# Batch 6 joins the batches with a merged matrix, and the merge is formed from W - c and 2c times the mask

**Profiler page.** How to read it: one execution, slowest core, us unless ns; L and a number is a source line. 1 busy time by engine, 2 the same in 40 slices (tenths; PEclk the granted TensorE clock), 3 DMA queues, 4 the chain that set the end, 5 groups by cost and what they waited for, 6 DMA issues and landing times.

```text
span 206.7 us, 2517 instructions
## 1 busy us (share of the span) xinstructions
PE 200.9 (97%) x896; PEld 164.6 (80%) x896; DVE 154.0 (75%) x172; ACT 107.0 (52%) x146; POOL 72.3 (35%) x69
## 2 busy tenths in 40 slices
PE   7899999999999999999999999999999999999994
PEld 5478889888888888888888888887886888888882
DVE  0656598989998764565939399489999994879931
ACT  3603238566867782565475445358358656346000
POOL 2223554053076025249961997590600000000000
PEclk9999999999999999999999999999999999999999
DMA  5999998470731039441203112100000000000252
GB/s 146 390 355 413 361 281 285 119 263 34 231 125 51 0 113 442 209 128 76 89 16 128 75 57 75 74 0 2 2 0 3 0 0 0 0 3 0 101 224 80
DMA packets 8940, 25.59 MB, mean 124 GB/s; under 512 B 1120, under 2 KB 1376, under 8 KB 8800
## 3 DMA queue, kind: packets, MB, share of 16 engines
q1 hardware_dynamic: 8496, 24.78, 33.7%
q10 hardware_dynamic: 432, 0.66, 0.9%
HBM read 23.33 MB, written 2.10 MB: 123 GB/s over the span
## 4 chain that ended last, share of the span: by engine, by line
PE 92%; DMA 3%; DVE 3%; issue 1%; DVEq 0%; ACT 0%; ACTq 0%
PE q L1100 74%; DMA w<-w_dram 3%; PE q L1115 3%; PE q L1109 3%; PE q L1128 3%; PE q L1129 3%; PE q L1112 3%; PE q L1158 2%; DVE af_lo L881 1%; DVE t L898 1%; PE q L1143 1%; PE q L1147 1%; PE q L1142 1%; DVEq L24 0%; ACT w_hi L444 0%
## 5 line engine op out<-in xcount | busy, mean ns | idle before, releaser
L1100 PE MATMUL q<-ft_hi,w_hi 128*128 128x512 f32 x110 | 34.0, 390 | 0.0
L1100 PE MATMUL q<-ft_hi,w_lo 128*128 128x512 f32 x110 | 33.9, 389 | 0.0
L1100 PE MATMUL q<-ft_lo,w_hi 128*128 128x512 f32 x110 | 33.9, 389 | 0.0
L827 DVE TENSOR_TENSOR w_lo<-s_raw,w_hi 128x1280 fp32r<-128x1280 f32 x11 | 18.7, 1703 | 8.3 <-ACT w_hi L510 8.3
L1100 PEld LDWEIGHTS q<-ft_hi,w_hi 128*128 128x128 f32 x110 | 20.6, 188 | 4.6 <-ACT u L515 0.4
L1100 PEld LDWEIGHTS q<-ft_hi,w_lo 128*128 128x128 f32 x110 | 20.7, 188 | 4.3
L1100 PEld LDWEIGHTS q<-ft_lo,w_hi 128*128 128x128 f32 x110 | 20.7, 188 | 4.3
L333 POOL TENSOR_TENSOR s_raw<-s_raw 128x256 f32<-128x256 f32 x11 | 11.5, 1046 | 29.9 <-DMA s_raw<-gate_up_dram 29.9
L510 ACT CAST w_hi<-s_raw 128x1280 fp32r<-128x1280 f32 x11 | 14.0, 1269 | 12.7 <-PE q L1100 10.8
L1100 PE MATMUL q<-af_lo,df_hi 128*128 128x512 f32 x70 | 19.6, 391 | 0.5 <-DVE af_lo L881 0.5
L1100 PE MATMUL q<-af_hi,df_lo 128*128 128x512 f32 x70 | 19.5, 389 | 0.0
(11 more groups left out here) (118 smaller groups left out, 409.1 us busy)
## 6 DMA issues: line engine op xcount, KB each, us to landing
mask<-mask_dram SPq DMA_DIRECT2D x16, 512.0 KB, 7.9
s_raw<-gate_up_dram SPq DMA_DIRECT2D x11, 512.0 KB, 3.4
g_raw<-gate_up_dram SPq DMA_DIRECT2D x11, 256.0 KB, 2.9
d_raw<-down_dram SPq DMA_DIRECT2D x1, 2816.0 KB, 9.6
xT<-xT_dram SPq DMA_DIRECT2D x8, 256.0 KB, 6.5
yT_dram<-y SPq DMA_DIRECT2D x7, 256.0 KB, 2.1
w<-w_dram ACTq DMA_DIRECT2D x2, 256.0 KB, 5.0
w<-w_dram SPq DMA_DIRECT2D x2, 256.0 KB, 5.8
```

What stands on the lines that cost most here:

```text
L827: nc.vector.tensor_tensor(w5_lo[:, c % 2, :, :, :], s_raw[c % 2][:, 3:8, :, :], w5_hi[:, c % 2, :, :, :].bitcast(f32), ALU.subtract).then_ ...
L1100: return nc.tensor.matmul(out, stationary, moving, start=start, stop=True, skip_group_check=True)
```

**Timings so far.**

- median of three runs: 209.48 us
- the profiled execution's own time: 208.5 us
- its span in the trace: 206.7 us
- TensorE busy: 200.9 us (97%), 896 matmuls
- VectorE busy: 154.0 us (75%)
- ScalarE busy: 107.0 us (52%)
- GpSimd busy: 72.3 us (35%)

**Reference program.**

```python
# x (8, 128, 512), W (512, 512), mask (8, 512, 512) int32, coeff (8,), b (512,)
h = einsum('bsi,oi->bso', x, W) + b
h = h + einsum('bsi,bio->bso', x, 2 * mask - 1) * coeff[:, None, None]
up, gate = h @ W_up.T, silu(h @ W_gate.T)        # F = 1376
y = x + (gate * up) @ W_down.T
```

**Modification.** Batch 6 is projected with `project(6)` (12 matmuls) and not with `project_w(6)` and `project_sign(6)` (20). For batches 5, 6 and 7 the matrix W + c(2 mask - 1) is formed as (W - c) + 2c mask: ScalarE writes W - c to a buffer of its own, and VectorE multiplies the integer mask by 2c and adds, so that the signs of 5, 6 and 7 are not formed. Two small tiles hold -c and 2c. The low part of W moves to another place in memory. The lists of calls of all engines, and the order of the loads, are new.

```diff
-M_TYPE = (5, 7)
+M_TYPE = (5, 6, 7)
+LESS_C = (5, 6, 7)
...
-        w_lo = at("w_lo", [P, KT, D], o_raw + 8192, f32r)
+        w_lo = at("w_lo", [P, KT, D], o_ft + 8192, f32r)
...
+            def less_c(b, i):                       
+                a.wait_ge(s_coeff, 2)
+                for k in (2 * i, 2 * i + 1):
+                    a.wait_ge(s_w_in[k], 16)
+                if b - 2 in M_TYPE or b - 2 >= BH:
+                    a.wait_ge(s_h, b - 1)
+                nc.scalar.activation(w_less[b % 2][:, 2 * i:2 * i + 2, :], w[:, 2 * i:2 * i + 2, :], ACT.Identity,
+                                     bias=neg_c[:, b:b + 1]).then_inc(s_sg[b % 2][i], 1)
...
+            def scale_coeff():                      # VectorE
+                v.wait_ge(s_coeff_in, 16)
+                nc.vector.tensor_scalar(neg_c[:, :], coeff[:, :], -1.0, None, ALU.mult).then_inc(s_coeff, 1)
+                nc.vector.tensor_scalar(two_c[:, :], coeff[:, :], 2.0, None, ALU.mult).then_inc(s_coeff, 1)
...
             def make_m(b, i):
                 v.wait_ge(s_sg[b % 2][i], nth(b))
+                if b in LESS_C:
+                    v.wait_ge(s_mask_in[MASK_SLOT[b]][i], 16 * turn(b))
+                    tiles = mask_of(b)[:, 2 * i:2 * i + 2, :]
+                    nc.vector.scalar_tensor_tensor(
+                        out=tiles.bitcast(f32), in0=tiles, scalar=two_c[:, b:b + 1],
+                        in1=w_less[b % 2][:, 2 * i:2 * i + 2, :], op0=ALU.mult,
+                        op1=ALU.add).then_inc(s_m[b % 2][i], 1)
+                    return
...
             load_x(0)                               # the order of the loads, its head
+            load_x(1)
             load_w(2)
             load_w(3)
-            load_x(1)
+            load_gate(1)
+            load_bias()
             load_x(2)
+            load_mask(0)
+            load_mask(1)
             load_gate(0)
-            load_mask(0)
-            load_bias()
             load_coeff()
-            load_mask(1)
+            load_x(3)
             load_x(4)
-            load_x(3)
             load_mask(2)
             load_mask(3)
+            load_x(5)
             load_mask(4)
             load_mask(5)
...
             split_w(0)                              # ScalarE, the head of its list
+            split_x(1)
             split_w(1)
             split_w(2)
             split_w(3)
-            split_x(1)
...
             make_m(5, 0)                            # VectorE
+            add_bias(4)
+            make_m(5, 1)
             split_hT(3)
-            add_bias(4)
             add_sign(4)
-            make_m(5, 1)
-            split_x(5)
+            gate_lo(2)
             m_low(5, 0)
-            gate_lo(2)
+            make_m(6, 0)
+            make_m(6, 1)
             m_low(5, 1)
+            m_low(6, 0)
+            m_low(6, 1)
             split_x(6)
+            gate_lo(3)
             t_sums(4)
...
             transpose_h(3)                          # TensorE
+            project_sign(4)
             p1_early(0)
-            project_sign(4)
+            p1_early(1)
             p1_late(0)
-            p1_early(1)
+            p1_late(1)
+            p1(2)
+            p2(0)
             transpose_h(4)
-            p1_late(1)
-            p2(0)
+            p2(1)
             project(5)
-            p1(2)
-            p2(1)
             p1(3)
-            project_w(6)
+            project(6)
             p2(2)
             p1(4)
             transpose_h(5)
-            project_sign(6)
             p2(3)
...
             p3(10)
+            down_first(0, 2)
+            down_first(1, 1)
             down_first(0, 3)
-            down_first(1, 1)
+            down_first(0, 4)
             down_first(1, 2)
-            down_first(0, 4)
             down_first(1, 3)
             down_first(1, 4)
             down(1, 0)
```

More of the change, by code:

```diff
@@ L67, in build @@
         m_hi = [at(f"m_hi{s}", [P, KT, D], o_raw + 16384 * s, f32r) for s in range(2)]
+        w_less = [at(f"w_less{s}", [P, KT, D], o_raw + 16384 * s) for s in range(2)]
         m_lo = [at(f"m_lo{s}", [P, KT, D], o_raw + 16384 * s + 8192, f32r) for s in range(2)]
@@ L263, in _ @@
             load_mask(7)
-            load_x(7)
             load_gate(5)
+            load_raw(0)
             load_gate(6)
-            load_raw(1)
             load_gate(7)
-            load_raw(0)
             load_gate(8)
             load_gate(9)
+            load_raw(1)
             load_gate(10)
             load_raw(2)
+            load_down()
             load_raw(3)
-            load_down()
             load_raw(4)
@@ L375, in _ @@
             make_sign(3, 1)
+            gate_lo(1)
             make_sign(4, 1)
[L377 to L382, removed]
+            s3(0)
             s1(0)
             s2(0)
-            s3(0)
             s1(1)
+            s4(0)
+            s1(2)
             s2(1)
-            s4(0)
             s4(1)
+            s2(2)
             s3(1)
-            s1(2)
             s3(2)
+            s4(2)
             s1(3)
+            s2(3)
             s3(3)
-            s2(2)
-            s4(2)
-            s2(3)
             s4(3)
+            s3(4)
             s1(4)
@@ L401, in _ @@
             s4(4)
-            s3(4)
-            ds(0)
-            s3(5)
             s1(5)
             s2(5)
+            s3(5)
             s4(5)
+            s3(6)
             s1(6)
             s2(6)
-            s3(6)
             s4(6)
-            s3(7)
+            ds(0)
             s1(7)
             s2(7)
+            s3(7)
+            s4(7)
             s1(8)
-            s4(7)
+            s3(8)
             s2(8)
+            s4(8)
             ds(1)
-            s3(8)
-            s4(8)
-            s3(9)
             s1(9)
@@ L424, in _ @@
             s4(9)
-            s3(10)
+            s3(9)
+            ds(2)
             s1(10)
             s2(10)
-            ds(2)
+            s3(10)
             s4(10)
@@ L597, in _ @@
             split_w(3)
-            split_x(1)
             split_x(2)
+            gate_hi(0)
+            less_c(5, 0)
             split_x(3)
+            less_c(5, 1)
+            split_hT(0)
             split_x(4)
-            gate_hi(0)
-            split_hT(0)
+            gate_hi(1)
             split_hT(1)
+            split_x(5)
             split_hT(2)
             split_hT(3)
-            gate_hi(1)
+            gate_hi(2)
             m_high(5, 0)
+            less_c(6, 0)
+            less_c(6, 1)
             keep_p1(0)
-            split_x(5)
-            gate_hi(2)
-            take_hT(4)
+            keep_p1(1)
             m_high(5, 1)
+            m_high(6, 0)
+            m_high(6, 1)
             gate_hi(3)
             split_x(6)
-            keep_p1(1)
             gate_hi(4)
+            keep_p1(2)
+            take_hT(4)
+            less_c(7, 0)
+            silu_a(0)
+            less_c(7, 1)
+            keep_p1(3)
             t_high(4)
-            silu_a(0)
-            keep_p1(2)
-            keep_p1(3)
             silu_a(1)
@@ L624, in _ @@
             m_high(7, 0)
+            silu_a(2)
             take_hT(5)
-            split_x(7)
+            keep_p1(4)
             m_high(7, 1)
-            keep_p1(4)
-            silu_a(2)
             gate_hi(6)
-            t_high(5)
             keep_p1(5)
             silu_a(3)
+            split_x(7)
             gate_hi(7)
+            t_high(5)
+            keep_p1(6)
+            silu_a(4)
+            gate_hi(8)
             take_hT(6)
-            silu_a(4)
+            keep_p1(7)
             silu_a(5)
-            keep_p1(6)
-            gate_hi(8)
-            keep_p1(7)
+            gate_hi(9)
             t_high(6)
+            silu_a(6)
             weights_hi(0)
-            gate_hi(9)
-            silu_a(6)
             take_hT(7)
+            keep_p1(8)
             gate_hi(10)
+            keep_p1(9)
+            t_high(7)
             silu_a(7)
-            keep_p1(8)
-            keep_p1(9)
+            seed(0)
             keep_p1(10)
-            t_high(7)
             silu_a(8)
-            seed(0)
+            take_u2(0)
+            silu_a(9)
+            take_u4(0)
             weights_hi(1)
-            silu_a(9)
             silu_a(10)
-            take_u2(0)
             seed(1)
-            take_u4(0)
+            weights_hi(2)
             take_u2(1)
-            weights_hi(2)
-            take_u4(1)
             gate_b(0)
             seed(2)
+            take_u4(1)
+            af0_hi(0)
+            take_u2(2)
             weights_hi(3)
-            take_u2(2)
-            dform_hi(0)
             take_u4(2)
@@ L670, in _ @@
             seed(3)
+            weights_hi(4)
             take_u2(3)
-            weights_hi(4)
             gate_b(2)
+            af0_hi(1)
             take_u4(3)
-            af0_hi(0)
             seed(4)
+            dform_hi(0)
+            weights_hi(5)
             take_u2(4)
@@ L690, in _ @@
             gate_b(5)
```

(200 more changed lines are left out.)

16 lines of the change are left out of this document (8 added, 8 removed).

**Predicted.** TensorE was taken to bound the kernel, busy 200.9 of 206.7 us. The terms summed as 209.5 - 1.8 + 0.3 + 0.5 - 0.4 = 208.1 us; the prediction was 208.0 us, range 206.7 to 209.9.

**Outcome.** Change in run time: -1.0%.

The kernel after takes 206.73 us in the median of 4 runs (205.83 to 207.03), the kernel before 209.07 us in the median of its 4 (208.61 to 209.57). The ratio is 0.990, 95% interval 0.9873 to 0.9926. A later set of runs of the same two kernels on another chip gave 207.03 against 208.6 us, ratio 0.9901 (0.9863 to 0.994). The profiled execution after took 206.88 us with a span of 205.1 us, 1.6 us less than the one before.

The account below looks back on a forecast made before the run.

Parts of the forecast that it names:

- the main term: TensorE, batch 6's projection: the sign pass's eight matmuls go, worth 8 x 0.227 = 1.8 us, not the listed 3.1 us.
- The step that VectorE's added work would fit: VectorE, 35 to 50 us: some 3.5 us more work, yet batch 6's low half ready some 4 us before TensorE asks.
- The strongest way to the other side: VectorE delays low parts of gate weights 3 and 4; TensorE stalls some 3.5 us, kernel 211.2 us; chance of slower 0.17.
- The loss over the first 30 us: Start: x of batch 1 loads and is cast ahead of W's last pieces, delaying W's cast; about 0.7 us, counted 0.5.
- The small new waits: TensorE, expected with the merge's work moved to the engines beside it: about 0.3 us more.
- the step that gave ScalarE room for its six passes: ScalarE takes six passes of about 1.05 us and has the room for them.
- The end: Near the end, one more first-down-product piece ahead of the 0.5 us wait on a low part gives back about 0.4 us.

**Why the prediction was right, and where its steps missed.**

I forecast 208.0 us with a range of 206.7 to 209.9 us, and faster as the likeliest; the kernel went from 209.07 to 206.73 us, ratio 0.990. The direction and the main term were right, and the gain was larger than the 1.4 us I gave; 206.73 us lies only just inside the lower end of the range.

**The main cause is the eight matmuls that batch 6 no longer needs.** I priced them at 0.227 us each by the distance between starts, 1.8 us, and not at their listed 389 ns. The stretch of TensorE from batch 6's projection to the end of the gate work shrank by 1.80 us, and with eight throwaway matmuls put into the same projection of the changed kernel it grew by 1.81 us and the kernel took 208.45 us, ratio 0.9981 to the kernel before against 0.990. So the matmuls are about 1.7 us of the gain by these ratios (0.8% of 209, each ratio known to some 0.2 or 0.3%, and taken in different sets of runs), and all else nets some 0.4 us. The Trainium skill, in "TensorE: Matmul & The Clock Gate", section "Back-to-back issue gap", has about 216 ns for the isolated gap of a matmul of 512 columns and about 131 ns for a sustained stream of weight load and matmul. Eight matmuls would be 1.73 us by the first figure and 1.05 us by the second, as estimates from that page; this trace shows 227 ns for these float32r pairs at a granted clock of 1.0 (2.4 GHz), which is near the first and far from the second, and the measurement decides.

**The step that VectorE's added work would fit was right in size.** I expected batch 6's low half some 4 us before it is asked for; it was done at 42.75 us and asked for at 46.96 us, and TensorE was busy 5.00 of each 5 us from 35 to 50 us. I had added 3.5 us to VectorE; over the whole kernel its busy time rose by 1.6 us (154.0 to 155.6 us), in part because other passes became shorter: the low parts of the t sums by 1.4 us in total, those of the gate chunks by 0.6 us.

**But why it fits was missing.** I took W - c as six more passes of 1.05 us for which ScalarE had room, and the loss of GpSimd's signs as a side effect. With the signs formed in place on GpSimd again, and all three batches still merged, the changed kernel took 208.52 us, ratio 0.9988: the new formation is as necessary to the gain as the matmuls are. Without it VectorE waited up to 1.39 us for a sign pass, and its low-part pass beside one took 2.06 us where 1.22 us is normal, so a gate low part came 2.9 us later and TensorE waited 1.5 us. The Trainium skill's page "SBUF — State Buffer", section "Who interferes with whom", says that a VectorE instruction with two SBUF inputs contends with a GpSimd instruction that reads SBUF; the 2.06 us against 1.22 us agree with that. In that run's rows the gate low part is 2.9 us late, 2.1 us of it from longer passes and 0.8 us from the later merge; how the 1.8 us of the whole kernel divide between the two was not measured.

**The strongest way to the other side was the right danger.** I gave 211.2 us if VectorE's low parts came late. In the changed kernel they do not. But with the merge put alone into the kernel before, its signs on GpSimd and only the calls next to it moved, the time was 211.97 us, against 208.77 us of the kernel before beside it, with 4.0 us of TensorE waits from 40 to 60 us, mostly on VectorE's low parts. The new orders of calls and loads, which the forecast did not price, are worth more here than the matmuls (some 3.4 us): with them, and the signs still on GpSimd, the merged form took 208.52 us. Which of the moved calls count was not tried.

**The loss over the first 30 us, forecast at +0.5 us, was wrong in its reason.** Its size came out by luck: TensorE reached the transposes of batch 3 0.53 us later. I expected the cast of W's pieces to come later, because x of batch 1 loads ahead of them. That wait became shorter: the second piece's matmul started at 7.10 us, where it had been 7.83 us, and TensorE was 0.24 us ahead at 15 us. The loss came elsewhere. The cast of x of batch 3 stood behind the first W - c pass of 1.16 us, which itself waited 0.22 us for the coefficients, whose 4 KB landed 10.2 us after issue, queued behind masks and x. That cost 0.7 us at 20 us. Yet exchanging those two calls gave nothing, 207.06 us against 207.03 us: TensorE was 0.67 us sooner at 21 us and then waited 1.03 us at 35 us, behind the landing of batch 5's mask.

**The small new waits, forecast at 0.3 us, were 0.45 us, and not where I looked for them.** I expected them from VectorE's added work. They lie between the transposes of batch 3 and batch 6's projection, and none is on batch 6's matrix. The largest share, some 0.24 us at 37.75 us, is ScalarE's: TensorE waited for a copy of gate chunk 0 that stood behind the two W - c passes of batch 6. So the step that gave ScalarE room for its six passes missed too: they took 1.15 us each and not 1.05 us, and ScalarE was busy for the whole of 35 to 40 us.

**The end, forecast at 0.4 us back, was mis-sized:** it gave 0.7 us. One more piece of the first down product now stands ahead of the low part that the second one waits for. The wait of 0.5 us on that low part went, and with it the slow restart of the matmuls behind it (1.79 us from the first pass to the second before, 1.14 us after). With that piece moved back to its old, earlier place, the wait of 0.50 us was back; that run also had a wait of 1.2 us of its own making, so its 209.31 us do not size the term.

By the traces the shifts of TensorE, stretch by stretch, add up to -0.24 + 0.77 + 0.45 - 1.80 - 0.09 - 0.71 = -1.62 us, the difference between the two profiled executions. The medians of the first set differ by 2.3 us and those of the later set by 1.6 us, and the interval of the first ratio reaches from 1.5 to 2.7 us. Whether the unprofiled runs gain more than the 1.6 us of the traces is therefore open.

**What to carry to other kernels.**

Where TensorE is full, price a removed matmul by the distance between starts, and take it at that price only if the engines beside it can deliver the operands: the same eight matmuls were worth -1.8 us with the new formation and its order, and were buried under 4.0 us of waits without them. The order of the calls counts as much as their number. An algebraic rewrite that drops a pass between a late load and its consumer, and takes GpSimd away from beside VectorE's two-input passes, can be worth as much as the matmuls it makes room for. Ask too what the engine that takes the work over delays by it: ScalarE's new passes held up a cast at 20 us and a copy at 37 us. Before repairing a wait near the start, look for the next load that sets a later point: 0.67 us gained ahead of a mask's landing was all lost at it.

**What the runs showed of the hardware that was not expected.**

A VectorE subtraction of 128 x 1024 with both inputs in SBUF took 1.22 us alone and 2.06 us with a GpSimd pass of 1.24 us beside it; the low part of a batch's t sums, 128 x 1280, took 2.31 and 2.03 us in the kernel before at the two places where a GpSimd pass ran beside it and 1.49 and 1.50 us at the other two, and 1.48 us all four times in the kernel after, where GpSimd was idle at those times. A load of 4 KB took 10.2 us from issue to landing when it stood in one queue behind loads of 256 to 512 KB that ran at some 400 GB/s.
